# A perceiver block's head: a load, two splits and some constants in another order

### Which function is being tuned?

```python
k = (encoder_seq @ Wk.T + bk).reshape(B, T_enc, N_HEADS, D_HEAD)
v = (encoder_seq @ Wv.T + bv).reshape(B, T_enc, N_HEADS, D_HEAD)
kv = jnp.einsum('bthd,bthe->bhde', k, v)
att = jnp.einsum('bqhd,bhde->bqhe', q, kv) * scale
```

### What does the change do?

Four things move in the head; no work is added or taken away.

- The load of batch 2's first chunk is issued when the sums of batch 0 are complete, before the load of Wk, and no longer behind it.
- ScalarE makes all of batch 0's turns before it converts batch 1's second chunk.
- VectorE takes batch 0's turned sums before the split of batch 1's second chunk, and splits batch 1's third and fourth chunks before the sum copy and the split of Wv.
- Batch 2's first split moves from before batch 1's transposes to behind its sum copy, and the constants from before them to the end of batch 1's work.

```diff
@@ sync: loads
             next_tail(1)
+            sp.wait_ge(ctx_sum, FIRST_SUMMED[0])
+            load_ctx(2, 0)
             sp.wait_ge(ctx_sum, NADD + SUMMED[0])
             sp.dma_start(wk[:, :, :], blocks(a["WkT"])).then_inc(ld_wk, 16)
-            with sp.Fori(2, B) as b:
+            for c in range(1, CH + 1):
+                next_ctx(2, c)
+            next_tail(2)
+            with sp.Fori(3, B) as b:
                 for c in range(CH + 1):
                     next_ctx(b, c)
                 next_tail(b)
@@ scalar
             ctx_high(1, 0, False)
-            turn(0, range(0, 10))
+            turn(0, range(0, 16))
             ctx_high(1, 1, False)
-            turn(0, range(10, 16))
@@ vector
             query_copy(2)
+            turned_sums(0)
             ctx_low(1, 1)
+            flip_up(0)
             query_copy(3)
-            turned_sums(0)
-            flip_up(0)
+            ctx_low(1, 2)
+            ctx_low(1, 3)
             dve.wait_ge(consts, 11 + NE)
             sum_copy(0)
             dve.wait_ge(w_hi, 2)
             dve.tensor_tensor(wvl[:, :, :], wv_raw, wvh[:, :, :].bitcast(F32), ALU.subtract).then_inc(w_lo, 1)
-            ctx_low(1, 2)
-            ctx_low(1, 3)
             gl_low(0)
-            ctx_low(2, 0)
+
+            def sums_of(b):
+
+                flip_low(b)
+                with_tail(b, False)
+                straight_sums(b)
+                sum_copy(b)
+                if isinstance(b, int):
+                    ctx_low(b + 1, 0)
+                turned_sums(b)
+                flip_up(b)
+                ctx_low(b + 1, 1)
+                kv_keep(b - 1)
+                ctx_low(b + 1, 2)
+                ctx_low(b + 1, 3)
+                gl_low(b)
+
+            sums_of(1)
             dve.tensor_reduce(samepos[:, :], ident[:, :].rearrange("p (m q) -> p q m", q=8), AX_X, ALU.add).then_inc(samepos_done, 1)
...
-            def sums_of(b):
...
-            sums_of(1)
             with dve.Fori(2, B - 1) as b:
                 ctx_low(b + 1, 0)
                 sums_of(b)
```

More of the change, by code:

```diff
@@ L1648, in _ @@
             sums_of(1)
+            dve.tensor_reduce(samepos[:, :], ident[:, :].rearrange("p (m q) -> p q m", q=8), AX_X, ALU.add).then_inc(samepos_done, 1)
+            dve.wait_ge(samepos_done, 1)
+            dve.tensor_scalar(apart[:, :], samepos[:, :], 1.0, -MASKED, ALU.subtract, ALU.mult).then_inc(samepos_done, 1)
+            dve.tensor_reduce(hm4[:, :], ident[:, :].rearrange("p (n j) -> p j n", j=4), AX_X, ALU.add).then_inc(pick_done, 1)
+            dve.tensor_reduce(which[:, :], ident[:, :].rearrange("p (n j) -> p n j", j=4), AX_X, ALU.add).then_inc(pick_done, 1)
+            dve.wait_ge(pick_done, 2)
+            dve.tensor_reduce(batch_of[:, :], which[:, :].rearrange("p (r b) -> p b r", b=B), AX_X, ALU.add).then_inc(pick_done, 1)
             with dve.Fori(2, B - 1) as b:
```

### What does the profiler show before the change?

One profiled execution on the slowest core, in us unless ns is written; L12 is line 12 of the kernel. 1 busy time (PEld: TensorE's weight loads), 2 busy tenths in 40 slices (PEclk: granted clock), 3 DMA queues, 4 the chain that ended last, 5 costly groups with the idle time before them and its releaser, 6 DMA issues.

```text
span 566.7 us, 11771 instructions
## 1 busy us (share of the span) xinstructions
PE 547.8 (97%) x4875; PEld 468.0 (83%) x4875; DVE 379.6 (67%) x482; ACT 283.2 (50%) x486; POOL 245.4 (43%) x182
## 2 busy tenths in 40 slices
PE   9997859999999999999989999999999999999997
PEld 6886749898898989897769998978788888888886
DVE  4898468688686859584678557466685357867741
ACT  4687179494949679592551461423331213434220
POOL 2299977576685867679014101103344443000000
PEclk9999979999999999999999999999999999999999
DMA  8732552333234152304460004205823222899602
GB/s 306 250 136 70 224 171 90 111 123 118 93 101 158 74 161 98 111 2 125 165 224 2 13 3 149 75 2 162 219 81 142 75 75 75 202 243 214 158 0 75
DMA packets 31415, 69.13 MB, mean 122 GB/s; under 512 B 6929, under 2 KB 6929, under 8 KB 28433
## 3 DMA queue, kind: packets, MB, share of 16 engines
q1 hardware_dynamic: 31376, 68.58, 38.8%
HBM read 67.39 MB, written 1.18 MB: 121 GB/s over the span
## 4 chain that ended last, share of the span: by engine, by line
PE 84%; POOL 3%; DVE 2%; DMA 1%; ACT 1%; issue 1%; SPq 0%; POOLq 0%; DVEq 0%
PE ps L367 18%; PE ps L369 18%; PE ps L368 18%; PE ps L932 8%; PE ps L952 3%; PE ps L956 3%; POOL psum_tmp L528 3%; PE ps L948 2%; PE ps L943 2%; PE ps L947 2%; PE ps L942 2%; PE ps L1004 1%; PE ps L1241 1%; DMA raw<-in_ctx 1%; PE ps L1224 1%
## 5 line engine op out<-in xcount | busy, mean ns | idle before, releaser
L528 POOL TENSOR_TENSOR psum_tmp<-psum_tmp,raw 128x512 f32<-128x512 f32 (+1 forms) x86 | 158.6, 1844 | 30.5 <-DVE lo L1487 22.4
L932 PE MATMUL ps<-hi 128*128 128x256 f32 (+1 forms) x384 | 120.1, 314 | 3.9 <-DVE lo L1487 3.9
L932 PEld LDWEIGHTS ps<-hi 128*128 128x128 f32 x384 | 72.9, 190 | 6.1 <-DVE lo L1487 4.2
L1487 DVE TENSOR_TENSOR lo<-raw,hi 128x2048 fp32r<-128x2048 f32 (+1 forms) x28 | 72.1, 2575 | 8.0 <-ACT hi L602 7.8
L626 ACT ACTIVATE kv<-par 32x320 f32<-32x320 f32 x112 | 52.6, 469 | 46.2 <-DVE par L1535 44.8
L367 PE MATMUL ps<-hi,gh 128*128 128x512 f32 x192 | 75.5, 393 | 0.0
L369 PE MATMUL ps<-hi,gl 128*128 128x512 f32 x192 | 74.8, 390 | 0.0
L368 PE MATMUL ps<-lo,gh 128*128 128x512 f32 x192 | 74.7, 389 | 0.0
L581 POOL TENSOR_TENSOR sx<-sx,raw 128x512 f32<-128x512 f32 x32 | 41.1, 1290 | 76.4 <-DVE raw L1877 76.4
L819 ACT ACTIVATE hi<-raw 128x2048 fp32r<-128x2048 f32 x14 | 26.8, 1917 | 88.5 <-PE ps L369 79.8
L367 PE MATMUL ps<-wvh,gh 128*128 128x512 f32 x128 | 51.6, 403 | 7.5 <-ACT mb L651 7.5
(11 more groups left out here) (231 smaller groups left out, 1205.5 us busy)
## 6 DMA issues: line engine op xcount, KB each, us to landing
raw<-in_ctx SPq DMA_DIRECT2D x22, 1024.0 KB, 4.8
raw<-in_ve SPq DMA_DIRECT2D x8, 1024.0 KB, 6.3
raw<-in_oe SPq DMA_DIRECT2D x8, 1024.0 KB, 8.0
wk<-gm_rows SPq DMA_DIRECT2D x8, 512.0 KB, 9.6
g<-gm_rows SPq DMA_DIRECT2D x8, 512.0 KB, 11.0
raw<-in_ctx SPq DMA_DIRECT2D x16, 128.0 KB, 4.1
cb<-in_ctx SPq DMA_DIRECT2D x8, 256.0 KB, 3.2
xres<-in_x SPq DMA_DIRECT2D x1, 1024.0 KB, 9.7
```

What stands on the lines that cost most here:

```text
L528: pool.tensor_tensor(psum_tmp[0:k, :], psum_tmp[0:k, :] if n else rows(order[0]), rows(t)[0:k, :], ALU.add).then_inc(ctx_sum, 1)
L932: pe.matmul(dst, hi[:, t, cols], x, start=start and opens, stop=t == CH * ROWS - 1 and closes, skip_group_check=True)
L1487: dve.tensor_tensor(lo[rows, r, :], ctx_rows(b, c)[rows, :, :], hi[rows, r, :].bitcast(F32), ALU.subtract).then_inc(ctx_lo, 1)
```

### How fast was the old version?

| | before |
|---|---|
| time, median of 3 runs | 568.47 us (567.96 to 569.43) |
| profiled execution: time, span | 568.38 us, 566.7 us |
| TensorE matmul busy | 547.8 us (97%) |
| VectorE, ScalarE, GpSimd busy | 379.6, 283.2, 245.4 us |
| first 130 us: TensorE's waits for other engines | 3.9 and 7.5 us the longest |
| TensorE's granted clock, 50 to 60 us and 70 to 80 us of the span | 0.83 and 0.66 (1.00 in the other stretches of 10 us up to 120 us) |

### Did it help?

The kernel now needs 1.3% less time.

The changed kernel takes 561.39 us (median of 4 runs, 560.58 to 562.37) where the kernel before took 568.72 us in the same session. The ratio is 0.9872, with a 95% interval of 0.9851 to 0.9893: 7.3 us less.

What follows compares the result with a forecast made beforehand. The prediction took TensorE, busy 97% of the span, as the bound. The third Gram moving from 84.3 to 76.5 us, less 1.7 us at half clock, gave a 6.1 us gain: 562.4 us, range 559.6 to 565.8.

Steps and rivals of the forecast that it cites:

- The second Gram ends near 59 us: Head: with the split at issue ahead of sum copy and weight split, that Gram ends near 59 instead of 63.5 us.
- TensorE's wait of 3.9 us: Second Gram: the wait for the second batch's third chunk's split goes; the second chunk's later split costs about 1 us.
- The third batch's first load is issued near 53 us: Head: issued near 53 instead of 58 us, landing by 60; products end near 71 instead of 83.9 us.
- GpSimd's sums of the second batch then end last: Before the third Gram: twelve sums start some 3 us later, take 20.5 to 22 us, end near 73.5.
- The third Gram starts at 76.5 us, less 1.7 us for half clock: Starts at 76.5 instead of 84.3 us; about 5.5 us idle before it costs 1.7 us at half clock.
- The gain lasts to the end: Behind the third Gram: every batch keeps slack, TensorE needing 32 us and GpSimd 25 to 27, so 6.1 us last.
- The way to slower: Second batch's sums all at 3.18 us, 38 us in all: third Gram 9 us later, 577 us; slower 0.03.

### Why was the prediction right?

The forecast was 562.4 us (559.6 to 565.8); measured were 561.39 us, a gain of 7.3 us where 6.1 were forecast. The main cause: TensorE had waited 7.5 us in the products of the first batch, for ScalarE's copy behind VectorE's transposes, which stood behind a split whose chunk was loaded late; with the chunk loaded early and its split behind the transposes, those start when the second Gram ends, at 58.8 us instead of 71.7, and the third Gram starts 8.0 us sooner, counted from the queries.

- *The second Gram ends near 59 us, TensorE's wait of 3.9 us in it turns into about 1 us.* It ended at 58.7 us with a wait of 1.2 us. Right.
- *The third batch's first load is issued near 53 us, lands by 60, and the products of the first batch end near 71.* Issued at 52.3, converted from 59.0, products ended at 69.8. Right.
- *GpSimd's sums of the second batch then end last: 20.5 to 22 us long, done near 73.5.* They took 20.4 us and ended at 71.95. The mechanism was right: VectorE sat idle 8.4 us for them, and TensorE 5.3 us for the split behind. When the additions were cut to half the columns, every wait of TensorE between the queries and the fourth Gram went and the kernel took 552.7 us.
- *The third Gram starts at 76.5 us, less 1.7 us for half clock.* It started at 75.1 us and lost 1.4 us. The forecast's own terms, sums done at 73.5, the copy and a 2.60 us split, add up to 76.8 us with the copy's 0.75; the split took 2.28 us, and the sums were done 1.5 us sooner than forecast. The gain came out about 1 us larger than forecast: the third Gram was 1.4 us sooner than forecast (0.6 us of that because the queries happened to begin sooner in this profile) and the clock cost 0.3 us less, while that Gram's start before was 83.7 us and not the 84.3 that was taken. The 0.6 us at the queries are luck and not the change's.
- *The gain lasts to the end.* It does: 6.6 us at the fourth Gram counted from the queries, 7.2 us with those 0.6 us, and 7.0 us in the spans.
- *The way to slower: every addition takes 3.18 us.* Only the additions that ran beside VectorE's splits took that long; that was two of the twelve, the other ten took 1.3 us.

What the prediction did not say was how the parts share the gain, and read as a sum of two waits taken away it would mislead. The parts do not add up. With the early load alone the kernel took 560.7 us. With VectorE's order around the second Gram alone (the split that waits for the load, and the constants, behind the transposes) it took 561.2 us. Either is the whole gain, since either breaks the same chain. The order of the first batch, which takes away the 3.9 us wait, made the kernel slower alone: 572.2 us against 568.5 before, with a wait of 15.0 us in place of 7.5, because it starts GpSimd's sums 2.3 us later and the load hangs on them. With this order alone undone in the changed kernel, the 3.9 us wait came back and the time was 560.3 us against 561.4, no loss: the 5.3 us wait went in its place. The constants alone, moved behind the second batch's work, were worth 1.3 us (567.2 us).

No order of VectorE's work that was tried beat the changed kernel clearly. The best had the third batch's first split ahead of all that waits for GpSimd and the constants in VectorE's idle time; it took 560.1 us (ratio to before 0.9856, 0.9839 to 0.9874), and its interval overlaps the changed kernel's (0.9851 to 0.9893). Two more orders, the same but with the constants behind the second batch's work in the one and the early split in every batch in the other, started the third Gram 6 us sooner and took 561.8 and 561.4 us: most or all of it was lost again behind that Gram, and I had forecast 554 to 559 us for them. In both profiles ScalarE stood idle for a load that waits for GpSimd's sums, 4.7 and 6.1 us, and VectorE's split of G came late by it; in the first the constants and a split, 4.7 us, stood ahead of the transposes besides. So the step that failed in my forecasts of these two, and that stands in the prediction as well, is to count GpSimd as slack because its 25 to 27 us per batch are less than TensorE's 32: its sums also hold back a batch's loads. For the change itself that step did no harm, as the gain lasted. Halving the additions, with nothing moved, gave 8.7 us. Which of the ways from these sums to TensorE holds most (the sum copy, the loads, or the slowed VectorE) stays open.

### What carries over to other kernels?

When TensorE waits for an engine that works in order, follow the chain to the operation that waits for a load, and ask what stands behind it without needing it: moving either the load or that work can be worth the whole wait, and doing both is worth no more. A wait that ends sooner buys nothing if the next one ends at a time set elsewhere, here by GpSimd's running sums, so compare when each stage starts and not how long TensorE waited. Test each part of a reordering alone, since one part can cost 3.7 us alone, as here, and be hidden by another.

### What did the runs show of the hardware?

VectorE and GpSimd hold each other up for the length of an instruction in these traces. In the changed kernel GpSimd's addition that started at 51.60 us, 0.2 us behind VectorE's split of the weights (51.37 to 53.66 us), took 3.21 us; the nine from 59.63 us took 12.32 us, 1.37 each with their gaps, beside transposes and sums that VectorE reads from PSUM in whole or in part, or beside an idle VectorE. The rows are the split and the slow addition.

```profile
51.37 2.29 DVE L1628 TENSOR_TENSOR wvl<-sx,wvh 128x2048 fp32r<-128x2048 f32 x1
51.60 3.21 POOL L533 TENSOR_TENSOR psum_tmp<-wk 128x512 f32<-128x512 f32 x1 [3.80 <-DVE sx L1576]
```

It works the other way too. In the rows below, VectorE's sum of 256 columns took 1.54 us beside an addition of 512 columns in the changed kernel; in the kernel with half columns it took 0.96 us beside an addition of 256 columns, and 0.41 us when GpSimd was done (at 39.27 us).

```profile
40.44 1.54 DVE L1550 TENSOR_TENSOR g<-g,kv 128x256 f32<-128x256 f32 x1
```

```profile
38.60 0.96 DVE L1549 TENSOR_TENSOR g<-g,kv 128x256 f32<-128x256 f32 x1
39.48 0.41 DVE L1551 TENSOR_TENSOR g<-g,kv 128x256 f32<-128x256 f32 x1
```

By the Trainium skill, page "SBUF — State Buffer", section "Who interferes with whom", a VectorE instruction with two inputs in SBUF contends with a GpSimd instruction that reads SBUF, the second to issue is blocked until the first ends, and one with at most one SBUF input outside the two-port modes does not contend. The rows agree: 53.66 us, the split's end, plus one undisturbed addition of 1.3 us is 54.96 us, and the slow one ended at 54.81. For a schedule it means that an earlier start of GpSimd's work can be eaten by its neighbour: moved 2.8 us forward, the sums ended 0.6 us sooner.

Which of the two is held up can differ between profiles of the same stretch of a program. The rows are VectorE's split of G and GpSimd's second and third addition in two kernels that are the same up to there. In the first VectorE's split took 2.50 us and the two additions 4.60; in the second the split took 3.34 us and the additions 2.66, and TensorE's wait for that split was 2.4 us instead of 0.5.

```profile
55.00 2.50 DVE L1564 TENSOR_TENSOR gl<-g,gh 128x2048 fp32r<-128x2048 f32 x1 [2.18 <-ACT gh L651]
54.05 4.60 POOL L533 TENSOR_TENSOR psum_tmp<-psum_tmp,wk 128x512 f32<-128x512 f32 x2
```

```profile
55.88 3.34 DVE L1564 TENSOR_TENSOR gl<-g,gh 128x2048 fp32r<-128x2048 f32 x1 [2.70 <-ACT gh L651]
54.41 2.66 POOL L533 TENSOR_TENSOR psum_tmp<-psum_tmp,wk 128x512 f32<-128x512 f32 x2
```

The fall of TensorE's clock came with a short wait in some runs and not in others, and it did not follow the wait's length. In the stretch of 40 to 50 us the changed kernel had a wait of 1.2 us and a granted clock of 1.00. With the third batch's first load put back behind Wk's it had 1.8 us and 0.86, and from the second Gram's first product to the first product behind it went 22.8 us instead of 20.65, 1.5 us more than the longer wait accounts for. With the first sum copy ahead of two splits it had a longer wait, 2.3 us, and a clock of 1.00: there the same distance is 21.8 us, the longer wait and nothing more. The rows are of these last two kernels, in this order. How long the lower level lasts differs as well: behind a wait of 3.9 us the kernel before had 0.83 in one stretch of 10 us, the kernel with the early load alone 0.82 and 0.84 in two.

```profile
40.00:50.00 10.00, 8.23 (x47) 7.50 (x46) 10.00 (x10) 8.02 (x12) 7.25 (x4) 0.86 0.42 143
...
40.00:50.00 10.00, 7.72 (x51) 7.00 (x50) 10.00 (x11) 6.42 (x11) 8.41 (x5) 1.00 0.43 147
```
